# An accumulating transfer for the softmax denominator: two chunk sums per batch on TensorE, and the reciprocal in two halves

### What does this kernel compute?

```python
def _L0_xattn_ref(query, key, value, mask, Wq, Wk, Wv, Wo):
    Q = (query @ Wq).reshape(b, q_len, G, Hpg, dh)
    K = (key @ Wk).reshape(b, kv_len, G, dh)
    V = (value @ Wv).reshape(b, kv_len, G, dh)
    Q = Q / math.sqrt(dh)
    scores = jnp.einsum('bqghd,bkgd->bghqk', Q, K)
    scores = scores + m * rel[None, None, None]
    scores = jnp.where(mask[:, None, None, None, :], scores, neg)
    w = jax.nn.softmax(scores, axis=-1)
    out = jnp.einsum('bghqk,bkgd->bqghd', w, V)
    return out.reshape(b, q_len, G * Hpg * dh) @ Wo

def _L0_ffn_ref(x, w_gate_up, w_proj):
    gu = jnp.einsum('bsd,hd->bsh', x, ternary_quant(w_gate_up))
    gate, up = jnp.split(gu, 2, axis=-1)
    hn = rms_norm(_silu(gate) * up)
    return jnp.einsum('bsh,dh->bsd', hn, ternary_quant(w_proj))

x = x + _L0_xattn_ref(_layernorm(x), ctx_2048, ctx_2048, mask, Wq, Wk, Wv, Wo)
x = x + _L0_ffn_ref(_layernorm(x), w_gate_up, w_proj)
```

### Which lines change?

GpSimd issues, for each batch, one DMA that adds chunk 1 of the exponentials (1,792 f32 in each of 128 partitions, 896 KB) onto chunk 0 in SBUF. It is issued once the values have been multiplied with chunk 0 and the exponentials of chunk 1 are there. TensorE sums chunk 2 and the combined chunk 0; the second of these two sums moves to the following step, behind the keys of batch b + 2, in the tail behind `out_projection(3)` (batch 6) and behind the sum of chunk 2 (batch 7). The reciprocal becomes two instructions of half the columns, in steps 1 to 5 one ahead of and one behind the last maxima of the step. The values of batch b + 2 go to bank 4 in every step, `pvc_done` is raised by the products with the values, and the loads of weights and `weigh` change places in GpSimd's stream.

```diff
@@ -177,8 +177,8 @@
             sem(n) for n in ("xt_done", "xt_copied", "q_done", "q_copied", "kt_done", "k_copied", "v_done", "v_copied"))
         mx_done, mx_read, max_h, max_split, mt_done, max_copied = (
             sem(n) for n in ("mx_done", "mx_read", "max_h", "max_split", "mt_done", "max_copied"))
-        sc_done, exp_done, pvc_done, pv_copied, rec_done, o_done = (
-            sem(n) for n in ("sc_done", "exp_done", "pvc_done", "pv_copied", "rec_done", "o_done"))
+        sc_done, exp_done, pvc_done, e_added, sums_done, pv_copied, rec_done, o_done = (
+            sem(n) for n in ("sc_done", "exp_done", "pvc_done", "e_added", "sums_done", "pv_copied", "rec_done", "o_done"))
         abs_done, mean_done, mean_copied, scale_done, mask_done, sign_done, signed, hat_done, rest_done, w_done = (
             sem(n) for n in ("abs_done", "mean_done", "mean_copied", "scale_done", "mask_done", "sign_done", "signed",
@@ -271,14 +271,19 @@
             load_weights(1)
             pool.wait_ge(max_in[0], max_uses(0))
             load_weights(2)
-            load_weights(3)
-            pool.dma_start(w_pr_v[:, :, :], w_proj.rearrange("(c p) n -> p c n", p=P)).then_inc(w_in[KD], 16)
             def weigh(b):
                 pool.wait_ge(pv_copied, b + 1)
-                pool.wait_ge(rec_done, b + 1)
+                pool.wait_ge(rec_done, 2 * (b + 1))
                 o = o_t[:, :, b * S:(b + 1) * S]
                 pool.tensor_tensor(o, o, rec[:, :].rearrange("p (r n) -> p r n", r=R), ALU.mult).then_inc(o_done, 1)
+            def add_chunks(b):
+                pool.wait_ge(pvc_done, 3 * b + 1)
+                pool.wait_ge(exp_done, score_pairs(b, 1, 1))
+                pool.dma_start(e_sb[:, 0:G * RS], e_sb[:, G * RS:2 * G * RS], accum_op=ALU.add).then_inc(e_added, 16)
             def quantize_rest(n):
                 hat, w = w_hat[:, n % 2, :], w_sb[:, n * NCH:(n + 1) * NCH]
@@ -293,13 +298,24 @@
                 pool.tensor_tensor(rstd[:, t:t + 1], rstd[:, t:t + 1], half_pow[:, 0:1], ALU.pow).then_inc(rstd2_done, 1)
+            add_chunks(0)
+            load_weights(3)
             for b in range(1, B - 1):
                 pool.wait_ge(mx_read, row_pairs(b + 1, 1, 0))
                 quantize_rest(2 * b - 1)
-                weigh(b - 1)
-            for t in range(3):
-                invert_deviation(t)
+                if b < B - 2:
+                    add_chunks(b)
+                    if b == 1:
+                        pool.dma_start(w_pr_v[:, :, :], w_proj.rearrange("(c p) n -> p c n", p=P)).then_inc(w_in[KD], 16)
+                    pool.wait_ge(mx_done, row_pairs(b + 2, 0, 0))
+                    weigh(b - 1)
+            weigh(B - 3)
+            invert_deviation(0)
+            invert_deviation(1)
+            add_chunks(B - 2)
+            invert_deviation(2)
             weigh(B - 2)
+            add_chunks(B - 1)
             invert_deviation(3)
             invert_deviation(4)
             weigh(B - 1)
@@ -364,7 +380,13 @@
             def exp(b, c, p, at):
                 act.wait_ge(sc_done, score_pairs(b, c, p))
                 if b and p == 0:
-                    act.wait_ge(pvc_done, 3 * (b - 1) + c + 1)
+                    if c == 0:
+                        act.wait_ge(sums_done, 2 * b)
+                    elif c == 1:
+                        act.wait_ge(e_added, 16 * b)
+                        act.wait_ge(pvc_done, 3 * b - 1)
+                    else:
+                        act.wait_ge(sums_done, 2 * b - 1)
                 act.activation(e_v[:, c, 2 * p:2 * p + 2, :], pair[at][0:KC, :, 0:RS], ACT.Exp).then_inc(exp_done, 1)
             def double_abs(n):
@@ -408,7 +430,7 @@
                 if b == 0:
                     copy_queries(6)
                 if b + 2 < B:
-                    copy_values(b + 2, 5 if b else 4)
+                    copy_values(b + 2, 4)
                 copy_means(2 * b + 1, B01)
                 if b == 0:
                     copy_queries(7)
@@ -520,11 +542,13 @@
                     dve.wait_ge(max_in[(b - 1) % 2], max_uses(b - 1))
                 dve.tensor_copy(max_sb[:, :], bank[at][0:MROWS, 0:S // 2].bitcast(BF16)).then_inc(max_copied, 1)
-            def invert(b):
-                dve.wait_ge(pvc_done, 3 * (b + 1))
+            def invert(b, *parts):
+                dve.wait_ge(sums_done, 2 * (b + 1))
                 if b:
                     dve.wait_ge(o_done, b)
-                dve.reciprocal(rec[:, :], bank[DEN][:, 0:RS]).then_inc(rec_done, 1)
+                for k in parts:
+                    cols = slice(k * RS // 2, (k + 1) * RS // 2)
+                    dve.reciprocal(rec[:, cols], bank[DEN][:, cols]).then_inc(rec_done, 1)
             def quantize_signs(n):
                 k, w = n % 2, w_sb[:, n * NCH:(n + 1) * NCH]
@@ -596,9 +620,13 @@
                 maxima(b + 1, 1, B01, B23)
                 maxima(b + 1, 2, B67, B01)
                 if b:
-                    invert(b - 1)
+                    invert(b - 1, 0)
+                    if b == B - 2:
+                        invert(b - 1, 1)
                 maxima(b + 1, 3, B67, B23)
                 split_max(b + 1)
+                if 0 < b < B - 2:
+                    invert(b - 1, 1)
                 if b == B - 2:
                     add_attention(0)
                 quantize_signs(2 * b)
@@ -616,7 +644,7 @@
                 step(b)
             add_attention(2)
             normalise(0)
-            invert(B - 2)
+            invert(B - 2, 0, 1)
             normalise(1)
             add_attention(3)
             x2_low(0)
@@ -625,7 +653,7 @@
             x2_low(1)
             add_attention(4)
             x2_low(2)
-            invert(B - 1)
+            invert(B - 1, 0, 1)
             def hidden(n):
                 half, j = n // KH, n % KH
@@ -787,17 +815,21 @@
                         pe.wait_ge(q_copied, 2 * R)
                 for g in range(G):
                     to = slice(g * DH, (g + 1) * DH)
-                    pe.matmul(bank[PV][to, 0:RS], v_sb[0:KC, b % 3, c, to], e_v[:, c, g, :],
-                              start=(c == 0), stop=(c == NC - 1))
+                    last = pe.matmul(bank[PV][to, 0:RS], v_sb[0:KC, b % 3, c, to], e_v[:, c, g, :],
+                                     start=(c == 0), stop=(c == NC - 1))
+                last.then_inc(pvc_done, 1)
             def weight_sums(b, c):
-                if c == 0 and b:
-                    pe.wait_ge(rec_done, b)
+                if c == 2 and b:
+                    pe.wait_ge(rec_done, 2 * b)
+                if c == 0:
+                    pe.wait_ge(e_added, 16 * (b + 1))
                 for g in range(G):
                     to = slice(g * DH, (g + 1) * DH)
                     last = pe.matmul(bank[DEN][to, 0:RS], ones[0:KC, 0:DH], e_v[:, c, g, :],
-                                     start=(c == 0), stop=(c == NC - 1))
-                last.then_inc(pvc_done, 1)
+                                     start=(c == 2), stop=(c == 0))
+                last.then_inc(sums_done, 1)
             def group_means(n, at):
                 pe.wait_ge(abs_done, n + 1)
@@ -894,12 +926,16 @@
                 pe.wait_ge(mx_read, row_pairs(nxt, 1, 0))
                 row_scores(nxt, 2, 1, B01)
+                if not more:
+                    weight_sums(b - 1, 0)
                 if b:
                     pe.wait_ge(pv_copied, b)
                 else:
                     pe.wait_ge(q_copied, 5)
                 if more:
                     keys(b + 2, 4)
+                    if b:
+                        weight_sums(b - 1, 0)
                 else:
                     pe.wait_ge(wo_in, 16)
                     out_projection(0)
@@ -918,15 +954,14 @@
                 pe.wait_ge(mx_read, row_pairs(nxt, 3, 1))
                 group_means(2 * b, B23)
-                if b:
-                    pe.wait_ge(rec_done, b)
-                else:
+                if b == 0:
                     pe.wait_ge(q_copied, 6)
                     queries(6)
-                    pe.wait_ge(k_copied, 3)
                 if more:
-                    values(b + 2, 5 if b else 4)
+                    pe.wait_ge(k_copied, b + 3)
+                    values(b + 2, 4)
                 else:
+                    pe.wait_ge(rec_done, 2 * b)
                     out_projection(1)
                 pe.wait_ge(exp_done, score_pairs(b, 1, 0))
                 group_means(2 * b + 1, B01)
@@ -938,21 +973,18 @@
                 pe.wait_ge(exp_done, score_pairs(b, 1, 1))
                 key_scores(b, 2, 1, B67)
                 if more:
-                    pe.wait_ge(k_copied, b + 3)
                     pe.wait_ge(v_copied, b + 3)
                 else:
                     pe.wait_ge(mean_copied, 2 * b + 2)
                     out_projection(2)
                     pe.wait_ge(x2_done, 2)
                 weighted_values(b, 0)
-                weight_sums(b, 0)
                 if more:
```

(7 more changed lines are left out.)

### Where does the old version spend its time?

How to read it: one execution, slowest core, us unless ns; L and a number is a source line. 1 busy time by engine, 2 the same in 40 slices (tenths; PEclk the granted TensorE clock), 3 DMA queues, 4 the chain that set the end, 5 groups by cost and what they waited for, 6 DMA issues and landing times.

```text
span 384.7 us, 5825 instructions
## 1 busy us (share of the span) xinstructions
PE 367.4 (96%) x2286; PEld 179.4 (47%) x2304; DVE 275.6 (72%) x466; ACT 163.9 (43%) x240; POOL 50.2 (13%) x47
## 2 busy tenths in 40 slices
PE   8889999999999999999999998999999999899796
PEld 3545546353535353544343455565444444444242
DVE  2724545689898979798975579789978788799511
ACT  1321244364646454553517544357453445344100
POOL 0310200231314040505121100000010000100000
PEclk9999999999999999999999999999999999999999
DMA  8995399420202020000000000000000000000101
GB/s 300 288 178 112 100 201 200 129 82 3 80 2 80 2 82 1 2 2 1 2 1 2 1 2 2 0 2 0 2 1 0 2 0 3 0 28 27 56 27 55
DMA packets 8582, 19.77 MB, mean 51 GB/s; under 512 B 1727, under 2 KB 4159, under 8 KB 8299
## 3 DMA queue, kind: packets, MB, share of 16 engines
q1 hardware_dynamic: 4604, 12.52, 9.9%
q0 software_dynamic: 3152, 6.29, 9.1%
q10 hardware_dynamic: 799, 0.60, 0.8%
HBM read 23.78 MB, written 1.84 MB: 67 GB/s over the span
## 4 chain that ended last, share of the span: by engine, by line
PE 70%; issue 14%; DVE 8%; ACT 3%; DMA 3%; ACTq 0%; POOLq 0%; POOL 0%; DVEq 0%
PE pair L1010 14%; PE pair L811 6%; PE pair L732 6%; PE pair L759 6%; PE pair L1036 6%; PE pair L790 5%; PE pair L746 5%; PE pair L739 5%; PE pair L798 4%; PE pair L771 3%; DMA q_bias<-q_rows 3%; PE pair L755 3%; DVE wqo L667 2%; PE pair L805 2%; ACT e_sb L368 2%
## 5 line engine op out<-in xcount | busy, mean ns | idle before, releaser
L1010 PE MATMUL pair<-x2t,w_sb 128*128 128x384 f16 (+1 forms) x512 | 99.6, 352 | 0.0
L505 DVE TENSOR_REDUCE row_max<-pair 112x2 f32<-112x750 f32 x64 | 57.7, 934 | 30.3 <-PE pair L759 30.3
L1010 PEld LDWEIGHTS pair<-x2t,w_sb 128*128 128x128 bf16 x512 | 50.0, 98 | 47.8 <-issue 2.0
L368 ACT ACTIVATE e_sb<-pair 125x896 f32<-125x896 f32 x48 | 42.2, 917 | 17.1 <-PE pair L771 16.7
L759 PE MATMUL pair<-k_sb,q_all 32*112 32x375 f32 x256 | 33.0, 473 | 0.0
L444 ACT ACTIVATE ffn_f<-pair 128x384 f32<-128x384 f32 (+1 forms) x32 | 17.2, 538 | 32.2 <-PE pair L1010 32.0
L746 PE MATMUL pair<-xo_t,wqo 128*128 128x448 f32 x64 | 25.7, 547 | 0.8 <-ACT xo_t L342 0.8
L527 DVE RECIPROCAL rec<-pair 128x448 f32<-128x448 f32 x8 | 23.6, 2949 | 3.6 <-PE pair L798 3.6
L373 ACT ACTIVATE w2abs<-w_sb 128x1024 bf16<-128x1024 bf16 x24 | 25.3, 1056 | 1.1 <-DVE w_hat L541 1.1
L811 PE MATMUL pair<-wqo,xo_t 128*128 128x512 f32 x56 | 25.5, 598 | 0.0
L379 ACT ACTIVATE w_scale<-pair 128x1024 bf16<-128x1024 f32 x24 | 24.4, 1017 | 2.4 <-PE pair L805 2.4
(11 more groups left out here) (96 smaller groups left out, 489.7 us busy)
## 6 DMA issues: line engine op xcount, KB each, us to landing
ctx_sb<-ctx_t SPq DMA_DIRECT2D x8, 750.0 KB, 4.5
w_sb<-w_gu POOLq DMA_DIRECT2D x4, 1024.0 KB, 11.6
w_sb<-w_proj POOLq DMA_DIRECT2D x1, 2048.0 KB, 24.0
x_sb<-x SPq DMA_DIRECT2D x7, 256.0 KB, 5.8
out<-wqo SPq DMA_DIRECT2D x7, 256.0 KB, 2.0
wqo<-wq SPq DMA_DIRECT2D x1, 1024.0 KB, 7.8
wqo<-wo SPq DMA_DIRECT2D x1, 1024.0 KB, 5.8
q_bias<-max_sb SPq DMA_DIRECT2D x32, 1.8 KB
```

The costliest lines, as they stand in the source:

```text
L368: act.activation(e_v[:, c, 2 * p:2 * p + 2, :], pair[at][0:KC, :, 0:RS], ACT.Exp).then_inc(exp_done, 1)
L505: dve.tensor_reduce(row_max[:, 2 * p:2 * p + 2, r], pair[at][0:S, :, 0:NKEY], AX_X, ALU.max) \
L1010: last = pe.matmul(bank[to][:, 0:cols], w_gu_v[:, j, c, col:col + P], x2t[:, part, c, at:at + cols], start=(c == 0 and part == 0), stop=(c ...
```

### What were the times without the change?

| | |
|---|---|
| time, median of 3 runs | 386.51 us (386.35 to 387.86) |
| profiled execution | 386.82 us, span 384.7 us |
| TensorE busy (matmul) | 367.4 us, 96% of the span |
| VectorE busy | 275.6 us, 72% |
| ScalarE busy | 163.9 us, 43% |
| GpSimd busy | 50.2 us, 13% |
| chain that ended last | PE 70%, issue 14%, VectorE 8%, ScalarE 3%, DMA 3% |
| granted TensorE clock | full in all 40 slices |

### What did the forecast say?

The prediction took the middle steps to be bound by a loop through TensorE, ScalarE and VectorE, not TensorE alone. Its terms, +1.5 - 3 + 4 = +2.5 us, gave 389.0 us, between 382.5 and 397.0 us.

### What happened to the run time?

Run time went up by 7.2%.

The changed kernel takes 414.73 us (median of 6) against 386.54 us (median of 6): ratio 1.0718, 95% interval [1.0685, 1.0752], 28 us slower. One of the six executions of the changed kernel, at 420.29 us, was in a slower state, and the ratio leaves it out. The profiled execution has a span of 412.1 us against 384.7 us.

What follows compares the result with a forecast made beforehand.

Steps and rivals of the forecast that it cites:

- direction: Whole kernel: the change makes it slower, 389.0 us; chances faster 0.28, within 0.5% 0.24, slower 0.48.
- the sum behind the keys: Five steps: scores behind the combined sum put in after the keys, and the loop, come 0.3 us later each, +1.5 us.
- the time given back: Steps 0, 6 and the tail, where TensorE has few waits, give back about 3 us from the removed sums.
- the transfer: 896 KB takes 8 to 9 us; steps have room, but TensorE stands about 4 us for batch 7's before the feed-forward net.
- The removed sums give little back in the middle steps: Middle steps: removed sums lie at the end, where VectorE still quantizes; little returns of at most 7.5 us.
- The wait for the reciprocal: Behind the keys: the reciprocal, formerly started before the keys end, must wait about 1.5 us for the combined sum.
- the halving: Reciprocal in two halves: saves as much as its wait, since only 1.5 of 2.95 us stand before the last maxima.

### Why the prediction failed by 26 us, though its direction held

The main cause of the outcome is not the sums but what the change moved in GpSimd's stream: `weigh`, which now runs beside VectorE's bf16 product on the quantized weights, and two weight loads, which now run beside the small transfers of the row maxima. With both put right and all else as changed, the ratio fell from 1.0718 to 1.0299: 16 of the 28 us. The prediction forecast 389.0 us, in a range up to 397.0 us. Its sum had three terms, the sum behind the keys, the time given back and the transfer, and put what moved in GpSimd's stream at nothing, without a reason. This is the step that failed first of all; two of the three terms were too small besides, and the third too large. The direction was right, but more than half of the loss came from where the prediction did not look.

- **The removed sums give little back in the middle steps.** Right. With the sums of chunk 1 simply left out of the kernel before (its denominators then lack that chunk), a step stayed at 19.68 us, and the whole kernel gained 1.7 us of the at most 7.5 us of matmul time. TensorE at 96% busy did not make it the limit of these steps by itself: the step is a loop through row scores, maxima, group means and quantization, and the time that TensorE gained went into waits of that loop. The 3 us that steps 0, 6 and the tail were to give back were too much: steps 0 and 6 of the changed kernel are 0.7 and 0.6 us shorter.
- **The sum behind the keys holds up the reciprocal and the scores, +0.3 us a step.** The place was right, the size was not. The wait for the reciprocal was put at about 1.5 us. The rows that it was read from give 1.9 us (keys to 137.73 us, a sum of 0.94 us, a reciprocal that started at 136.75 us), and VectorE waited 1.86 us. But this wait is not what remains. With the moved `weigh` and loads put right, the first half of the reciprocal was over 0.30 us before the row scores were ready, and the second half ended within 0.03 us of the weight scales that VectorE needs next. So the halving did its work. The scores, however, stand behind the new sum on TensorE and came 0.88 us later in the step, not 0.3 us, and the step took 20.54 us against 19.68 us: 0.86 us each, some 4 us in five steps instead of 1.5 us.
- **The transfer takes 8 to 9 us, and only batch 7 stands for it, for 4 us.** The transfer was quicker, 6.3 to 8.0 us in the changed kernel, and still the term was too small: with `weigh` and the loads put right, giving batches 6 and 7 their three sums back took 8.3 us off, 5 to 7 us between executions of the same mean granted clock. TensorE waited 2.5 us for batch 7's. What failed here is that batch 6 was not counted. Its sum is due behind one output projection, the wait there was only 0.8 us, but behind that sum stand the reciprocal (2.97 us), VectorE's next residual sum and the next output projection, which waited 2.4 us.
- **What was not in the sum: `weigh`.** The prediction took GpSimd, 13% busy, for free. In the changed kernel `weigh` started 0.06 us before VectorE's last product of the step, the product took 1.83 us instead of 0.69 us, and TensorE stood for 1.8 us ahead of the next row scores. In steps 2, 4 and 5 the granted clock fell to 0.5 for a few us; these took 23.3 us, and step 3, without such a fall, 21.7 us. With the loads put right, holding `weigh` back until the product was done took the kernel from 410.7 to 398.9 us. The Trainium skill names a reason, in the GPSIMD Engine Reference, section Key points: GpSimd shares its SBUF interfaces with VectorE, and they contend where VectorE's instruction has two SBUF inputs. The trace agrees: the product with two SBUF inputs went from 0.69 to 1.83 us, the maxima read from PSUM stayed at 1.78 us beside the same `weigh`.
- **What was not in the sum: the loads.** The 1 MB load moved behind the first accumulating transfer, and the 2 MB load behind the second. In step 1 four transfers of 1.8 KB then took 6.8 us to land, TensorE waited 3.5 us and ran at half clock for some 10 us behind that; the step grew by 9.2 us. With the loads alone put back it went from 28.9 to 23.2 us. With `weigh` alone put right step 2 went up, from 23.4 to 27.1 us, as its small transfers now stood in the path behind the 2 MB load (5.9 us). The two losses hide each other: put right alone, `weigh` and the loads took 5.6 and 4.0 us off (5.6 and 5.8 us by the fastest executions), together 16 us. On the mechanism, the Trainium skill says in DMA: Bandwidth & Descriptors, section Issuing engines are not separate DMA queues, that transfers from different engines run on the same 16 DMA engines and interleave. The trace agrees: the small ones were issued by SyncE, the loads by GpSimd. Putting the loads back has a price too: in the kernel with both put right the first accumulating transfer took 9.8 us, and TensorE waited 1.07 us for it. Why it took longer there was not tried.

With `weigh`, the loads and the last two batches put right, a ratio of 1.0085 was left, 3.3 us. Steps 1 to 5 of that kernel are 4.5 us longer than before, 0.9 us each and 1.1 us in step 1, and its step 1 starts 0.75 us earlier. None of the forms tried with the transfer came below the kernel before.

### What carries over to other kernels?

When a change frees time on the busiest engine, first leave that work out and see whether the stage gets shorter; here 64 matmuls less left a step at 19.68 us. Then go through every instruction that the change moves, also on engines that are nearly idle: look in the timeline at what each will run beside, since a wait on an event that comes earlier now releases it onto something else. Keep bulk loads out of the stretch in which small transfers stand in the path, and give a transfer of 6 us a place where 6 us of independent work follow for every engine that needs its result, not only for the one that waits for it.

### What did the runs show of the hardware?

- An accumulating SBUF-to-SBUF transfer of 896 KB of f32 landed 6.3 to 8.0 us after its issue in the changed kernel, up to 10.1 us with the weight loads put back, and kept GpSimd for 0.9 us; VectorE's uint16 operation on two SBUF inputs beside that issue kept its 0.69 us.
- A wait of TensorE of 1.6 us just ahead of step 2 was followed by a granted clock of 0.50, one of 1.84 us just ahead of step 3 by no fall. Windows of the changed kernel, in the columns of those above (the granted clock stands behind POOL):

```profile
99.00:102.00 3.00, 2.30 (x20) 1.05 (x24) 2.97 (x6) 0.00 (x0) 0.78 (x1) 1.00 1.14 174
102.00:105.00 3.00, 3.00 (x24) 0.91 (x17) 1.62 (x2) 0.54 (x1) 2.13 (x1) 0.50 0.91 125
...
120.00:123.00 3.00, 1.25 (x15) 0.26 (x9) 2.97 (x4) 1.03 (x2) 1.63 (x2) 1.00 0.77 153
123.00:126.00 3.00, 2.91 (x24) 1.18 (x28) 2.97 (x6) 0.11 (x1) 0.00 (x0) 1.00 0.78 158
```

Steps 2, 4 and 5, with a fall, took 1.6 us longer than step 3 without one (23.3 against 21.7 us), so such a wait of 1.6 to 1.8 us can cost about twice itself, and not in each case.
